# Four chained cross-attention layers on eight cores: whole-array matmuls, single-instruction maxima, and loads and first pieces placed anew

## The chip, the cores and the metric

The kernel runs on the 8 cores of one Trainium2 chip, one batch element to a core, with no exchange between them. A core has TensorE (PE; its weight loads are listed as PEld), VectorE (DVE), ScalarE (ACT), GpSimd (POOL) and the queue of SyncE (SP), from which nearly all DMAs are issued. The metric is the device time of the slowest core in microseconds (us). TensorE's clock has two granted levels in these rows: 1.0 (2.4 GHz) and 0.5 (1.2 GHz).

## The reference, cut to what matters

Four cross-attention layers are applied one after the other to the same 112x320 queries of a batch element; each attends to the same 375x512 context, with its own weights, and adds its result to its input.

```python
x = _L0_xattn_ref(x, ctx, ...)
x = _L1_xattn_ref(x, ctx, boxes, ...)
x = _L2_xattn_ref(x, ctx, ...)
x = _L3_xattn_ref(x, ctx, spatial, ...)
# each layer, with 20 heads of 16 channels:
q = heads(x @ w_q)
k, v = heads(text @ w_k), heads(text @ w_v)
p = softmax(q @ k.T * 0.25)
out = p @ v                       # L0 and L2: one softmax over the first 77 tokens, one over the rest
k2, v2 = heads(ip @ w_k_ip), heads(ip @ w_v_ip)   # small sets of 4 or 8 tokens in L0, L1, L3
out = out + softmax(q @ k2.T * 0.25 (+ mask in L1, + 0.5 * sem in L3)) @ v2
x = x + out @ w_out + b_out
# L3 alone: sem = l2norm(p @ text) . l2norm(ip), which needs text @ text.T
```

## The kernel before

**Pieces.** What depends on the context alone (keys K, values V, the small sets X, the Gram matrix G of layer 3) is cut into "pieces", matmul groups that each fill one PSUM bank of `pieces` and are copied out by ACT. `piece(nth, part)` issues one part of a piece. 320 channels are three tiles: two of 128 and one of 64. The key tiles hold all 375 tokens on the free axis. Keys 0 and 1 are four chunks of 128 context channels, each a 128-wide matmul (L835; L840 for the 77 text tokens in the two-segment layers L0 and L2). Key tile 2 has 64 channels only, and is packed: the first 188 tokens go to array columns 0 to 63 and the others to columns 64 to 127, so one chunk is two matmuls with 64-wide weights (L825, L830). In L1 and L3 the weights of keys 0, 1 and V are split in a high and a low half (fp32r): ACT copies the high part, POOL subtracts for the low part (L1661), and a chunk is three fp32r matmuls (L819); key tile 2 stays plain fp32 there.

**Edges.** A plain fp32 matmul shows as two instructions in the trace. Where 320 is cut as 128+128+64, the last matmul takes 64 rows or 64 columns of the array: in the queries (L890: 3x3 matmuls), the output projection (L1044: 3 matmuls for each of 5 head groups), the small scores (L982), and the last group of query and key selection (L908, L932).

**Scores and maxima.** Queries and keys are repacked in high and low parts into rows of `q_packed` and `k_packed` (ACT, DVE and DMA). For every head, `scores` (L952) makes one 112xT score tile in one of two banks, and DVE takes its negated maximum from PSUM (`max_of`, L1381; two reductions in L0 and L2). After every four heads (one "group", five a layer) `max_parts` on DVE splits the four maxima in two bf16 halves (L1389, L1390), `maxima` on PE transposes them into `misc` with four small bf16 matmuls (L970), and ACT copies them into rows of `q_packed`; only then do the transposed scores (L1000), the exponentials (L1250) and the products with V (L1021) of that group follow. Each layer ends with the projection (L1044), the residual on DVE (L1512) and the next layer's queries (L890).

**Order.** Each engine runs a fixed list. `make_plan` declares steps with an engine, a cost, what they wait for, and a chain (steps of one chain keep the order in which they were added); `Plan.order` then lists the steps of each engine by estimated begin and longest way to the end. All loads share the chain `"load"`, so SP issues them in the order in which the code adds them. Six weight slots are reused: a load waits on SP until the slot's last user is done.

**Opening.** SP loads the context in two halves, each with a half of `L0_kip`, then constants, `L0_k`, `x_t`, `wq`. PE does key tile 0 in full, then the queries between the halves of key tile 1, then key tile 2.

```python
L1389  step(v.tensor_copy(MXP[:, hs, :, 0], src))
L1390  v.tensor_tensor(MXP[:, hs, :, 1], src, MXP[:, hs, :, 0], ALU.subtract).then_inc(parts_ready, 1)
L1661  g_.tensor_tensor(WS[:, l % 2, 1, :, :], W[:, SLOT[SPLIT[l]], :, :], WS[:, l % 2, 0, :, :], ALU.subtract)
```

## Time and profile before

| | |
|---|---|
| runs of the kernel before | 240.52, 241.71, 243.11 us (median 241.71) |
| profiled execution: span of the slowest core (7) | 240.1 us |
| spans of the eight cores in it | 232.7 to 240.1 us |
| busy, core 7 | PE 218.4, PEld 171.5, DVE 135.1, ACT 107.6, POOL 75.9 us |
| mean granted clock, core 7 / core 2 | 0.910 / 0.969 |

The profile is of one execution; its own time is the span of its slowest core, 240.1 us, and the median of the runs shown is 1.6 us above it. The page's slices are 6 us each (240.1 / 40). A PE that is "busy" may be busy at either clock level, so a stage is read from its busy time and its clock together.

### The profile page before, as it was taken

What the parts mean: (1) busy time and instruction counts of PE and PEld (TensorE: products, weight loads), DVE (VectorE), ACT (ScalarE), POOL (GpSimd) and SP (SyncE); (2) the same over time, 40 slices, a digit from 0 to 9 for tenths busy, and PEclk for the clock granted to TensorE, in tenths of its full rate; (3) what the DMA queues carried; (4) which work ended last, traced back from release to release, by engine and by line L of the source; (5) the groups of instructions that cost most, each with busy time, mean ns of one, the idle gap of its engine ahead of it and who ended that gap; (6) DMA issues with size and microseconds to landing.
All of it is one profiled execution on the core that took longest, in us unless ns stands there. A gap on an engine that the chain in (4) does not pass through costs nothing.

```text
span 240.1 us, 4849 instructions; the slowest of 8 cores (232.7 to 240.1 us)
## 1 busy us (share of the span) xinstructions
PE 218.4 (91%) x1778; PEld 171.5 (71%) x1778; DVE 135.1 (56%) x363; ACT 107.6 (45%) x259; POOL 75.9 (32%) x114
## 2 busy tenths in 40 slices
PE   6569999979999999699999967999999989989992
PEld 6257786649878866588778845788888857868771
DVE  3330436765765118778741298684412895497872
ACT  2002763824661058546600664565115767466130
POOL 9970050327440003451200024345000069882000
PEclk9758999965999999956999996599999999999998
DMA  6998663790027299000482870005840000000000
GB/s 177 258 308 293 191 264 114 218 322 8 3 46 165 55 308 333 17 0 3 88 127 58 232 261 3 0 3 106 118 155 2 3 0 0 3 1 3 0 3 24
DMA packets 12215, 25.64 MB, mean 107 GB/s; under 512 B 2320, under 2 KB 3736, under 8 KB 12184
## 3 DMA queue, kind: packets, MB, share of 16 engines
q1 hardware_dynamic: 12032, 25.30, 37.0%
q8 instruction: 15, 0.25, 0.4%
q0 software_dynamic: 160, 0.03, 0.2%
q14 instruction: 8, 0.07, 0.1%
HBM read 20.73 MB, written 0.14 MB: 87 GB/s over the span
## 4 chain that ended last, share of the span: by engine, by line
PE 81%; DVE 10%; DMA 4%; issue 1%; SPq 1%; ACT 1%; DVEq 0%
PE pieces L819 14%; PE scores L952 7%; PE pieces L1096 7%; PE scores_t L1000 7%; PE o_acc L1021 6%; PE misc L890 5%; DMA weights<-in_L_k 4%; DVE neg_max L1381 4%; PE pieces L846 4%; PE scores L1044 4%; PE pieces L835 3%; DVE neg_max_parts L1389 3%; PE pieces L825 2%; PE scores_t L1044 2%; PE pieces L840 2%; DVE neg_max_parts L1390 2%
## 5 line engine op out<-in xcount | busy, mean ns | idle before, releaser
L1381 DVE TENSOR_REDUCE neg_max<-scores 112x1 f32<-112x77 f32 (+2 forms) x120 | 43.6, 407 | 27.1 <-PE scores L952 26.4
L1250 ACT ACTIVATE probs<-scores_t 128x448 f32<-128x448 f32 (+3 forms) x60 | 31.4, 539 | 23.9 <-PE scores_t L1000 23.5
L952 PE MATMUL scores<-k_packed,q_packed 116*112 116x368 f32 (+2 forms) x80 | 32.0, 427 | 2.9 <-DVE neg_max L1381 2.2
L1661 POOL TENSOR_TENSOR parts<-weights,parts 128x1280 fp32r<-128x1280 f32 x6 | 17.4, 2908 | 40.3 <-ACT parts L1159 40.3
L1000 PE MATMUL scores_t<-q_packed,k_packed 116*128 116x224 f32 (+3 forms) x120 | 26.0, 319 | 0.5 <-ACT q_packed L1159 0.5
L1000 PEld LDWEIGHTS scores_t<-q_packed,k_packed 116*128 116x128 f32 (+3 forms) x120 | 21.3, 212 | 4.8 <-issue 3.1
L952 PEld LDWEIGHTS scores<-k_packed,q_packed 116*112 116x112 f32 x80 | 15.2, 197 | 10.8 <-issue 5.3
L633 POOL TENSOR_TENSOR parts<-probs,parts 128x448 fp32r<-128x448 f32 (+1 forms) x12 | 13.6, 1150 | 27.4 <-ACT parts L1159 27.4
L1096 PE MATMUL pieces<-parts,gram 128*128 128x448 f32 (+2 forms) x90 | 21.6, 375 | 0.0
L819 PE MATMUL pieces<-parts,ctx_parts 128*128 128x320 f32 (+4 forms) x120 | 21.1, 319 | 0.0
L1159 ACT ACTIVATE q_packed<-misc 4x224 fp32r<-4x224 f32 x40 | 13.9, 348 | 10.6 <-PE misc L970 9.6
L819 PEld LDWEIGHTS pieces<-parts,ctx_parts 128*128 128x128 f32 (+4 forms) x120 | 17.5, 181 | 1.4
L1021 PE MATMUL o_acc<-probs,v 128*21 128x112 f32 (+3 forms) x480 | 18.2, 292 | 0.0
L1096 PEld LDWEIGHTS pieces<-parts,gram 128*128 128x128 f32 (+2 forms) x90 | 15.5, 183 | 1.8 <-issue 0.2
L1159 ACT ACTIVATE q_packed<-scores_t 52x224 fp32r<-52x224 f32 x40 | 14.1, 352 | 4.6 <-PE scores_t L904 2.9
L835 PE MATMUL pieces<-ctx,weights 128*128 128x290 f32 (+1 forms) x32 | 12.3, 517 | 2.7 <-issue 1.4
L1021 PEld LDWEIGHTS o_acc<-probs,v 128*21 128x21 f32 (+3 forms) x480 | 13.4, 113 | 1.9 <-issue 1.3
L1159 ACT ACTIVATE o_raw<-o_acc 128x224 f32<-128x224 f32 (+1 forms) x20 | 6.1, 305 | 18.2 <-PE o_acc L1021 18.0
L1159 ACT ACTIVATE v<-pieces 128x320 f32<-128x320 f32 (+5 forms) x13 | 5.2, 403 | 18.9 <-PE pieces L819 16.2
L1503 DVE TENSOR_TENSOR weights<-pieces,probs 128x448 f32<-128x448 f32 (+1 forms) x15 | 9.3, 623 | 6.5 <-PE pieces L1096 5.0
L1159 ACT ACTIVATE k_parts<-pieces 128x376 fp32r<-128x376 f32 (+1 forms) x12 | 5.1, 429 | 16.5 <-PE pieces L840 13.1
L890 PE MATMUL misc<-xt,wq 128*128 128x112 f32 (+3 forms) x72 | 12.3, 301 | 0.0
(170 smaller groups left out, 383.5 us busy)
## 6 DMA issues: line engine op xcount, KB each, us to landing
k_packed<-k_parts SPq DMA_DIRECT2D x18, 188.0 KB, 5.0
weights<-in_L_k SPq DMA_DIRECT2D x8, 320.0 KB, 5.9
weights<-in_L_v SPq DMA_DIRECT2D x8, 320.0 KB, 6.7
weights<-in_S_k SPq DMA_DIRECT2D x8, 320.0 KB, 7.3
weights<-in_S_v SPq DMA_DIRECT2D x8, 320.0 KB, 5.0
wq<-in_L_q SPq DMA_DIRECT2D x4, 480.0 KB, 6.7
wo<-in_L_o SPq DMA_DIRECT2D x4, 480.0 KB, 4.0
ctx<-in_ctx SPq DMA_DIRECT2D x4, 375.0 KB, 8.2
```

Of the source, the lines that this page charges most:

```text
L819: last = mm(out, left, right, start=(k == 0 and n == 0), stop=(k == NCK - 1 and n == 2))
L835: last = mm(dst[:, t0:m], w[:, k, 128 * i:128 * i + 128], ct[:, k, t0:m], start=(k == 0), stop=(k == NCK - 1))
L890: last = mm(MI[0:c1, t * SQ:(t + 1) * SQ], WQ[0:k1, k, 128 * t:128 * t + c1], XT[0:k1, k, :], start=(k == 0), stop=(k == NT - 1))
L952: mm(SB_[0:SQ, h % 2, 0:n], QP[0:XROWS, u, half, :], KP[l % 2][0:XROWS, u, 0:n], start=True, stop=True).then_inc(s_ready, 1)
L1000: last = mm(dst[:, t, :, :], KP[l % 2][0:XROWS, 2 * g + t, 128 * c:128 * c + r], QP[0:XROWS, 2 * g + t, :, :], start=True, stop=True)
L1021: last = mm(OT[32 * j:32 * j + VW, lo:lo + SQ], VA[l % 2][0:r, c, GH * g + j, :], PT[G % 3][0:r, c, j * SQ:(j + 1) * SQ], start=(c == 0), ...
L1044: last = mm(out_bank(l, t)[0:c1, 0:SQ], WO[:, g, 128 * t:128 * t + c1], OTN[:, g, :], start=(g == 0), stop=(g == GROUPS - 1 and l < 3))
L1096: last = mm(KVB[0:r, k % 2, 0:GH * SQ], GM[0:rj, a, at:at + r], PTS[0:rj, g % 2, b, j, :], start=(j == 0 and n == 0), stop=(j == i and n = ...
L1159: return nc.scalar.activation(dst, src, ACT.Copy, scale=scale)
L1250: nc.scalar.activation(PT[G % 3][0:r, c, :], ST[0:r, n % 2, 0:GH * SQ], ACT.Exp, scale=SCALE).then_inc(exp_done, 1)
L1381: last = v.tensor_reduce(MX[:, h, s:s + 1], SB_[0:SQ, h % 2, t0:t1], AX.X, ALU.max, negate=True)
L1661: g_.tensor_tensor(WS[:, l % 2, 1, :, :], W[:, SLOT[SPLIT[l]], :, :], WS[:, l % 2, 0, :, :], ALU.subtract).then_inc(w_low, 1)
```

## The change

- **Edges.** All matmuls of queries, projection, small scores, layer 3's value product and the last selections take 128 rows and 128 columns. The 64 extra columns read the next weights in memory (`wide`), padded at the end by a few zeros (`SPILL`); the extra rows hold zeros.
- **Maxima.** `max_of` writes each maximum as fp32r straight into a zeroed tile `MX` laid out for the transpose; `max_parts` and its two DVE instructions are gone; `maxima` is two fp32r matmuls with 66-wide weights in place of four bf16 ones. The packed rows shrink from 116 to 114.
- **Key tile 2** is the last 128 of the 320 channels (half of it repeats tile 1), in one bank with all tokens: whole matmuls, three fp32r products where the layer's weights are split. Its packing takes 6 DMAs a layer in place of 12, and two whole selections of it in L0.
- **Loads** have a chain each instead of a common one, so the plan puts them where their slot becomes free; the assumed rate is 270 in place of 330 GB/s, and several other costs of the plan change.
- **Opening.** SP loads first halves, then `x_t`, constants, `wq`, then second halves, then `L0_k`. PE does the first halves of all three key tiles (the third in the bank `o_acc`), the queries, the second halves, and the text tokens.

On PE, the opening before. `pieces<-ctx,weights` with 290 or 179 tokens are keys from `L0_kip`, with 77 keys from `L0_k`, `misc<-xt,wq` the queries, `scores_t<-q_parts` the query selection:

```order
L835 MATMUL pieces<-ctx,weights 128x290 x4
L840 MATMUL pieces<-ctx,weights 128x77 x4
L835 MATMUL pieces<-ctx,weights 128x290 x2
L890 MATMUL misc<-xt,wq 128x112 x6
L890 MATMUL misc<-xt,wq 64x112 x3
L835 MATMUL pieces<-ctx,weights 128x290 x2
L840 MATMUL pieces<-ctx,weights 128x77 x4
L825 MATMUL pieces<-ctx,weights 64x111
L825 MATMUL pieces<-ctx,weights 64x179
```

and after:

```order
L847 MATMUL pieces<-ctx,weights 128x290 x4
L847 MATMUL o_acc<-ctx,weights 128x290 x2
L899 MATMUL misc<-xt,wq 128x112 x9
L847 MATMUL pieces<-ctx,weights 128x290 x4
L847 MATMUL o_acc<-ctx,weights 128x290 x2
L852 MATMUL pieces<-ctx,weights 128x77 x8
L852 MATMUL o_acc<-ctx,weights 128x77 x4
L913 MATMUL scores_t<-q_parts,select 114x224 x4
L858 MATMUL pieces<-weights,ctx 77x320 x2
```

The matmuls that need `L0_k` (77 tokens) stood second and now stand last of the keys, and the queries stand ahead of every second half.

On DVE, the beginning of layer 1 (residual, low part of the queries, first maxima) before:

```order
L1512 SCALAR_TENSOR_TENSOR xt<-scores,bias,xt 128x112 x2
L1512 SCALAR_TENSOR_TENSOR xt<-scores_t,bias,xt 64x112
L1528 TENSOR_TENSOR q_parts<-misc,q_parts 128x336
L1381 TENSOR_REDUCE neg_max<-scores 112x1 x4
L1389 CAST neg_max_parts<-neg_max 112x8
L1390 TENSOR_TENSOR neg_max_parts<-neg_max,neg_max_parts 112x8
```

and after:

```order
L1512 SCALAR_TENSOR_TENSOR xt<-scores,bias,xt 128x112 x2
L1512 SCALAR_TENSOR_TENSOR xt<-scores_t,bias,xt 64x112
L1528 TENSOR_TENSOR q_parts<-misc,q_parts 128x336
L1389 TENSOR_REDUCE neg_max<-scores 112x1 x13
L1368 TENSOR_TENSOR k_parts<-pieces,k_parts 128x376
L1389 TENSOR_REDUCE neg_max<-scores 112x1 x2
```

The two small instructions after every four maxima are gone (L1389 is now the reduction).

On SP, from the loads for layer 1 to its packed keys, before (`S_k`, `S_v` are weights of the small sets; `wo`, `wq` of projection and queries):

```order
L702 DMA weights<-in_S_v 128x640 x4
L713 DMA wo<-in_L_o 128x960
L713 DMA wo<-in_L_o 128x640
L753 DMA wq<-in_L_q 128x960
L702 DMA weights<-in_L_k 128x640 x2
L702 DMA weights<-in_L_v 128x640 x2
...
L729 DMA k_packed<-k_packed 4x3760 x2
L735 DMA k_packed<-k_parts 16x4x752 x6
L738 DMA k_packed<-k_parts 16x2x188 x12
```

and after:

```order
L741 DMA wo<-in_L_o 128x960
L741 DMA wo<-in_L_o 128x640
L777 DMA wq<-in_L_q 128x960
L726 DMA weights<-in_S_v 128x640 x4
L726 DMA weights<-in_L_v 128x640 x2
...
L726 DMA weights<-in_L_k 128x640 x2
L726 DMA weights<-in_L_kip 128x640 x2
L756 DMA k_packed<-segments 2x10x376 x2
L762 DMA k_packed<-k_parts 16x4x752 x6
L764 DMA k_packed<-k_parts 16x2x376 x6
```

`wo` and `wq` now stand ahead of `S_v`, and layer 2's `L_k` and `L_kip`, which stood behind layer 1's packed keys, ahead of them.

The core of the diff:

```diff
 def split_piece(p):
...
-    return kind == "G" or kind in ("K", "V", "VT") and piece_weights(p)[0] in SPLIT and not (kind == "K" and i == 2)
+    return kind == "G" or kind in ("K", "V", "VT") and piece_weights(p)[0] in SPLIT
...
-        add("SP", "W", SMALL_LAYER.get(name[:2], int(name[1])), name, 1.1, [last], mb, "load")
+        add("SP", "W", SMALL_LAYER.get(name[:2], int(name[1])), name, 1.1, [last], mb, name)
...
+        if l == 0:
+            tiles = [("K", 0, i) for i in range(NT)]
+            for part in range(3):
+                for p in tiles:
+                    piece_part(p, part)
+            for p in tiles:
+                piece_done(p)
...
-        MX = sb("neg_max", [SQ, H, 2])
-        MXP = sb("neg_max_parts", [SQ, H, 2, 2], BF16)
+        MX = sb("neg_max", [SQ, GROUPS, 2, 2, HALF_AT], F32R)
...
+        def wide(flat_weights, k, t):
+
+
+            at = k * C + 128 * t
+            return flat_weights[:, at:at + 128]
...
+        def piece_bank(nth):
+
+            return OT if nth == 2 else KVB[:, nth % 2, :]
...
+        def key_channels(w, k, i):
+
+            at = (0, 128, C - 128)[i]
+            return w[:, k, at:at + 128]
...
-                    c1 = min(128, C - 128 * t)
                     for k in range(NT):
-                        k1 = min(128, C - 128 * k)
-                        last = mm(MI[0:c1, t * SQ:(t + 1) * SQ], WQ[0:k1, k, 128 * t:128 * t + c1], XT[0:k1, k, :],
+                        last = mm(MI[:, t * SQ:(t + 1) * SQ], wide(WQF, k, t), XT[:, k, :],
...
-                pe.wait_ge(parts_ready, GROUPS * l + g + 1)
+
+                pe.wait_ge(max_done, H * l + GH * g + GH)
...
-                for j in range(GH):
-                    t, half = j % 2, j // 2
-                    last = mm(MI[head_rows(half, 0, MROWS), t * SQ:(t + 1) * SQ],
-                              MXP[:, GH * g + j, :, :].rearrange("p s n -> p (s n)"), IDB[:, :],
-                              start=True, stop=True, tile_position=(0, HALF_AT * half))
+                for t in range(2):
+                    last = mm(MI[0:HALF_AT + MROWS, t * SQ:(t + 1) * SQ],
+                              MX[:, g, t, :, :].rearrange("p b r -> p (b r)")[:, 0:HALF_AT + MROWS], IDR[:, :],
+                              start=True, stop=True)
...
-                    c1 = min(128, C - 128 * t)
-                    last = mm(out_bank(l, t)[0:c1, 0:SQ], WO[:, g, 128 * t:128 * t + c1], OTN[:, g, :],
+                    last = mm(out_bank(l, t)[:, 0:SQ], wide(WOF, g, t), OTN[:, g, :],
                               start=(g == 0), stop=(g == GROUPS - 1 and l < 3))
...
-                    last = v.tensor_reduce(MX[:, h, s:s + 1], SB_[0:SQ, h % 2, t0:t1], AX.X, ALU.max, negate=True)
+                    last = v.tensor_reduce(MX[:, h // GH, h % 2, h % GH // 2, s:s + 1], SB_[0:SQ, h % 2, t0:t1], AX.X, ALU.max, negate=True)
```

## Rows read from the trace of the kernel before

**Rows 1.** The page: granted clock in 40 slices; chain by engine.

```profile
PEclk9758999965999999956999996599999999999998
...
PE 81%; DVE 10%; DMA 4%; issue 1%; SPq 1%; ACT 1%; DVEq 0%
```

**Rows 2.** Windows, core 7, layers 1, 2: length, busy PE PEld DVE ACT POOL, PEclk, DMA.

```profile
81.20:128.80 47.60, 44.99 (x391) 34.73 (x391) 27.95 (x65) 22.30 (x57) 9.97 (x13) 0.89 0.42 115
128.80:175.70 46.90, 43.44 (x392) 35.01 (x391) 27.16 (x79) 22.32 (x51) 12.42 (x18) 0.89 0.41 99
```

**Rows 3.** Windows view, layer 1, core 1.

```profile
85.30:126.30 41.00, 40.28 (x391) 30.79 (x390) 22.66 (x65) 22.18 (x57) 10.12 (x13) 1.00 0.47 133
```

**Rows 4.** Windows view, layer 2, core 2.

```profile
127.40:167.90 40.50, 39.42 (x392) 31.93 (x391) 25.07 (x78) 22.22 (x51) 12.54 (x18) 1.00 0.47 115
```

**Rows 5.** Lines by form, DVE, core 7: count, busy us, mean ns, idle before.

```profile
L1389 DVE CAST neg_max_parts<-neg_max 112x8 bf16<-112x8 f32 x20 | 11.6, 580 | 0.6
L1381 DVE TENSOR_REDUCE neg_max<-scores 112x1 f32<-112x367 f32 x20 | 10.2, 536 | 7.2 <-PE scores L952 6.8
...
L1390 DVE TENSOR_TENSOR neg_max_parts<-neg_max,neg_max_parts 112x8 bf16<-112x8 f32 x20 | 7.1, 355 | 0.7
```

**Rows 6.** Timeline, DVE, layer 1, core 7: start, us, instruction.

```profile
97.80 2.52 DVE L1389 CAST neg_max_parts<-neg_max 112x8 bf16<-112x8 f32 x1
```

**Rows 7.** Timeline, POOL, core 7.

```profile
57.91 2.98 POOL L1661 TENSOR_TENSOR parts<-weights,parts 128x1280 fp32r<-128x1280 f32 x1
...
97.40 2.89 POOL L1661 TENSOR_TENSOR parts<-weights,parts 128x1280 fp32r<-128x1280 f32 x1 [1.86 <-ACT parts L1159]
```

**Rows 8.** Waits view, core 7: us in total, times, longest.

```profile
PE misc L970 <- DVE neg_max_parts L1390: 6.5, 4, 2.6
```

**Rows 9.** Timeline, PE, two of these waits; in brackets the idle time before.

```profile
49.24 0.27 PE L970 MATMUL misc<-ident,neg_max_parts 112*4 112x112 bf16 x4 [1.07 <-DVE neg_max_parts L1390]
...
100.58 0.27 PE L970 MATMUL misc<-ident,neg_max_parts 112*4 112x112 bf16 x4 [1.90 <-DVE neg_max_parts L1390]
```

**Rows 10.** Timeline, PE, edges and whole matmuls, core 7.

```profile
114.74 1.02 PE L840 MATMUL pieces<-ctx,weights 128*128 128x77 f32 x8
...
123.00 0.70 PE L1044 MATMUL scores<-o_heads,wo 128*128 128x112 f32 x4
123.63 0.41 PE L1044 MATMUL scores_t<-o_heads,wo 128*64 128x112 f32 x2
123.97 0.70 PE L1044 MATMUL scores<-o_heads,wo 128*128 128x112 f32 x4
...
129.73 2.88 PE L890 MATMUL misc<-xt,wq 128*128 128x112 f32 x18
```

**Rows 11.** Timeline, PE, key pieces: split, packed tile 2, plain.

```profile
62.82 1.18 PE L819 MATMUL pieces<-ctx_parts,parts 128*128 128x368 f32 x6
...
66.85 0.85 PE L825 MATMUL pieces<-ctx,weights 128*64 128x188 f32 x8
...
95.30 1.27 PE L835 MATMUL pieces<-ctx,weights 128*128 128x298 f32 x4
```

**Rows 12.** Timeline, PE, opening, core 7.

```profile
6.43 1.22 PE L835 MATMUL pieces<-ctx,weights 128*128 128x290 f32 x4 [1.31 <-DMA weights<-in_L_kip]
9.08 2.13 PE L835 MATMUL pieces<-ctx,weights 128*128 128x290 f32 x4 [1.43 <-issue]
13.87 1.99 PE L840 MATMUL pieces<-ctx,weights 128*128 128x77 f32 x8 [2.66 <-DMA weights<-in_L_k]
...
25.01 0.56 PE L830 MATMUL pieces<-ctx,weights 128*64 128x77 f32 x6
...
29.01 2.42 PE L846 MATMUL pieces<-weights,ctx 128*128 128x320 f32 x8
```

**Rows 13.** Timeline, SP queue: packed keys of layer 1 and their issue times.

```profile
68.94 6.32 SPq L735 DMA_DIRECT2D k_packed<-k_parts  x6
75.31 7.74 SPq L738 DMA_DIRECT2D k_packed<-k_parts  x12
```

More of the change, by code:

```diff
@@ L131, in only_split @@
 def only_split(name):
-    return name in SPLIT and not name.endswith("_k")
+    return name in SPLIT
 def parts_before(s):
@@ L352, in piece @@
-        done = ("kv", nth, count - 1)
+                 for name in piece_weights(p) if name != "L0_kip"]
+        context = ("ctx", 1, 0) if l else ("first", 0, min(part, 1) if kind == "K" else 1)
+        if kind == "K" and TWO[l]:
+            us = us_pe(MAIN[l] - TXT, 2) if part < 2 else us_pe(TXT, 4)
+        elif kind == "K":
+            us = us_pe(MAIN[l], 2)
+        elif kind in ("V", "VT", "X"):
+            us = us_pe(C, 2)
+        elif kind == "XT":
+            us = us_pe(128, 3, False) + 0.2
+        elif kind == "VR":
+            us = us_pe(C // 2)
+        elif kind == "VW":
+            us = us_pe(C, 3)
+        elif kind == "G":
+            us = us_pe(T - 128 * i, 2)
+        else:
+            us = 0.15
@@ new lines, in piece_part @@
+        wait = loads if kind != "K" or part == count - 1 else loads[:len(loads) - 1]
+        if split_piece(p):
+            us = us_half(T - 128 * i if kind == "G" else C if kind != "K" else MAIN[l], 6)
+            wait, context = [("wl", SPLIT.index(n), 0) for n in piece_weights(p)], ("cl", 0, 0)
+        after = wait + [context] + free
+        if kind == "XT":
+            after.append(bank_user(("X", l, 0)))
+        if kind == "VW":
+            after += [("vbt", l, 0), ("WU", l, 0)]
+        if kind == "VR":
+            after.append(("kc", NTH["X", l, 0], 0))
```

254 lines of the change are left out of this document (101 added, 153 removed).

## The prediction

> **What bounds the kernel now.** I read the slices and the chain of waits first [rows 1]: TensorE holds 81% of the chain, and its clock drops to about half in four places (the opening, and once each in layers 0, 1 and 2). So there are two questions for each stage: how much PE work is queued, and at which clock it runs. The windows by layer answer both. Layer 1 takes 47.60 us on core 7 at a mean clock of 0.89, and 41.00 us on core 1, where the clock stays at 1.00 and PE is busy for 40.28 of it [rows 2, 3]; layer 2 takes 46.90 us on core 7 at 0.89, and 40.50 us on core 2 at 1.00, with PE busy for 39.42 [rows 2, 4]. An undisturbed layer is thus bound by PE work itself, and a disturbed one loses some 6.5 us more.
>
> What disturbs it is read from DVE. The cast L1389 of 112x8 numbers has a mean of 580 ns, more than the reduction L1381 over 367 columns with 536 ns, and its partner L1390 has 355 ns [rows 5]. The timeline shows why: one such cast took 2.52 us from 97.80 to 100.32, while POOL ran the 2.89 us subtraction L1661 from 97.40 to 100.29 [rows 6, 7]. It ends with POOL's instruction. PE waits for it with nothing else to do: four waits of L970 for L1390 make 6.5 us [rows 8], of which 1.07 us ends at 49.24 and 1.90 us at 100.58 [rows 9]. The clock falls within the two slices after these [rows 1].
>
> **The change part by part**, against the profiled execution's own 240.1 us.
>
> *Maxima.* The two bf16 instructions on DVE go (20 pairs, 11.6 + 7.1 us [rows 5]), and with them what POOL can hold up in this chain; the reductions that stay read PSUM, and their 20 of 367 columns average 536 ns although POOL works beside some of them. The four waits of 6.5 us on PE [rows 8] are the direct gain. What is late next is the reduction itself, which PE needs two heads back; some of the idle time may come back there. An fp32r result of this reduction is not in the trace; its price lies between nothing (below nothing it cannot be: the same reduction stays) and, if the stride or type cost as much as the low cast at its disturbed mean, 0.58 us for each. I take nothing, the nearest row being the same reduction with a plain result. The transpose becomes 2 whole fp32r matmuls in place of 4 small ones; L970's four take 0.27 us [rows 9], and two fp32r matmuls of L819's kind take 0.39 us (2/6 of 1.18 [rows 11]), so at most +0.1 us for each of 20 groups; I take zero, since the new ones have 112 columns in place of 368. Sum: -6.5 us, from -5 to -8.
>
> *The clock.* What does a drop cost beyond the wait ahead of it? Layer 1: 47.60 - 41.00 = 6.6 us [rows 2, 3], less the wait of 1.90 us: 4.7 us. Layer 2: 46.90 - 40.50 = 6.4 us [rows 2, 4], less the longest wait of 2.6 us [rows 8]: 3.8 us. Layer 0 has no undisturbed core; I give its drop the mean, 4.2 us. That is 12.7 us in all. In the two undisturbed layers PE had no such wait, so with the waits gone most drops should go. But the wait ahead of layer 0's drop is only 1.07 us, the first scores of every layer stay sparse on PE, and the slowest of eight cores counts. I take two of the three: -8 us, from 0 to -12.
>
> *Edges.* Eight whole matmuls with 77 columns take 1.02 us, drain included [rows 10], which I read as a pitch of 0.11 us. In the projection a group starts every 0.97 us (123.00, 123.97), of which the four whole instructions hold 0.63 and the two narrow ones 0.34 [rows 10]; six at 0.11 make 0.67. So a change of array shape costs about 0.15 us each way, and a group saves 0.30. Five groups in each of layers 0 to 2 lie on PE's path in a row; of layer 3's, two do, and three stand beside the closing chain of small steps and gain nothing: 17 x 0.30 = 5.1 us. The queries take 2.88 us for 18 instructions [rows 10]; 18 x 0.11 + 0.25 of drain is 2.2, so 0.65 us for each of layers 1 to 3 (layer 0's are counted in the opening): 2.0 us. The small scores lose two shape changes in each of three layers, 0.9 us. Sum: -8 us, from -5 to -9, the lower end if a chain on DVE or ACT takes the path over. The spilled columns cost nothing by themselves.
>
> *Third key tile whole.* A part of it is now 8 narrow instructions in 0.85 us; whole, it is 4 in 1.27 us, or 6 split ones in 1.18 us [rows 11]. So +0.4 us for each of two parts in layers 0 and 2, +0.4 for their 77 text tokens (8 instructions, 1.02 us [rows 10] against 0.56 and some for the packed ones [rows 12]), and +0.33 for each of two parts in layers 1 and 3: 2 x 1.2 + 2 x 0.66 = 3.7 us by whole durations. Successors cover the drain of some 0.2 us in each, and the two selections in layer 0 get simpler, so I take +3, from +2 to +4. The copy and the low part double from 188 to 376 columns on ACT and DVE, beside other work. The packing on SP falls from 12 issues in 7.74 us to 6 [rows 13]; PE did not wait for it, so it counts zero.
>
> The Trainium skill speaks against this part: "TensorEngine Tiling (Array Packing)", section Theoretical Speedup, gives up to twice the speed for an operand of 64 columns or fewer packed side by side. By it the whole tile would cost up to 0.85 us a part instead of 0.4, some +7 us in all, and the forecast would be 4 us higher. The trace does not bear that out: the whole matmuls hold PE for half as long again, not twice.
>
> *Opening.* The first halves land at 6.43, the second at 9.08, `L0_k` at 13.87 [rows 12]; the second halves' 695 KB took 2.65 us. In between now come `x_t`, constants and `wq`, by their shapes 168 + 147 + 480 = 795 KB, 3.0 us at that rate: queries can start near 9.5 us, second halves near 12.1 to 14, text weights near 15 to 17. PE has 12 + 12 + 24 instructions of keys: at full clock 3 x 1.22 = 3.7 us for a half [rows 12], 3 x 1.02 = 3.1 for the text [rows 10]. From the second half's landing: 12.1 + 3.7 + 3.1 = 18.9 us, or 20.8 with the later landing, against 25.57 before (25.01 + 0.56 [rows 12]). The first V piece stood 3.4 us after that, at 29.01; with all five query selections now in between, 4.2 us: 23.1 to 25, and up to 29 if the clock is low throughout, as 2.13 against 1.22 us for the same four instructions shows. I take 24.5: -4.5 us, from 0 to -6.
>
> *Order and loads.* The plan moves key pieces of layer 2 into layer 1's scores and those of layer 3 into layer 2's. I take zero for it, from -2 to +4. On SP, `wo` and `wq` pass ahead of `S_v`, 800 + 480 KB or 4.9 us at the rate above, while PE reaches the X piece that needs it some pieces after the first V piece; I count that as covered, and it costs the difference if not.
>
> Sum: -6.5 - 8 - 8 + 3 - 4.5 = -24 us, so 216.1 us for a profile like this one. The median of the runs lies 1.6 us above it: **217.7, say 218 us**.
>
> **The rivals.** *The clock drops stay*, or move: the gaps come back as waits for the reduction, or the opening. For it: layer 0's drop followed a wait of 1.07 us only, and drops have other places on other cores. Against: layers 1 and 2 each have a core without wait and without drop. Then the clock term is 0 and the opening about -2: 218 + 8 + 2.5 = 228 us.
>
> *All drops vanish and the new order fills the gaps*: -12.7 for the clock and -2 for the order, 218 - 4.7 - 2 = 211 us, down to 207 with the other terms at their good ends.
>
> *Lighter PE, another bound*: half of the edges' gain and of the waits return on DVE and ACT, and the drops stay. DVE is busy 27.16 of 46.90 us in layer 2 [rows 2], which leaves room, so this is small: 228 + 4 + 3 = 235 us.
>
> *Slower than before*: SP's queue. Layer 1's packed keys now stand behind the loads `L_k` and `L_kip` of layer 2, which wait on SP for POOL's low parts of layer 1's weights to be done. In the trace the second of these ends at 60.89 [rows 7], and packed keys were issued from 68.94 [rows 13]. Behind the wait come 4 load issues, 2 for the marks and 12 for the keys, at about 0.65 us (7.74 / 12) 12 us, and about 5 us to land: 61 + 17 = 78 us. Layer 1 opened at 81.20 [rows 2] and would open some 10 us earlier now, with its queries and their packing still ahead of its first scores, so that the keys would land just about when they are wanted. Every us by which POOL is later is one lost, in each of the layers that repeat this. It decides once the second low part ends past 63 us on a shortened time line; to turn the sum it would have to hold each of layers 1 to 3 by over 8 us: 243 us or more.
>
> **How the numbers follow.** Forecast (clock partly mended, 212 to 224): 0.57. Drops stay (224 to 231): 0.22. All vanish (205 to 212): 0.13. Another bound (231 to 239): 0.05. Slower (over 242): 0.03. Range 208 to 230 us, which leaves out about half of the third case's lower end, the top of the second, and the last two. A measurement of this kernel can tell about 1% from no change; between 239.3 and 244.1 I see 0.03. So faster 0.94, within 1% 0.03, slower 0.03.
>
> **What would show it.** Right: no DVE instruction over 1 us between scores and maxima; PE rows of the maxima without a wait over 0.5 us; PEclk at 9 in the slices of layers 1 and 2 on most cores; a projection group every 0.67 us; 18 query instructions in 2.2 us; first V piece near 24.5 us. Wrong: waits of the same size in front of `scores` on the reduction L1389, reductions well over 0.54 us, or SP waiting for POOL while layer 1's first scores wait for packed keys. A clock that falls without any wait on PE ahead of it would make the clock term wrong.

## The result, and the profile after

The changed kernel takes 0.858 of the time before (95% interval 0.849 to 0.867): 206.7 and 208.5 us in two executions, and a profiled one of 210.38 us with a span of 208.5 us on its slowest core (4). On the 241.7 us that the forecast started from, that is 207.4 us, just below its range (208 to 230) and 11 us below its 218. A second set, on another chip, gave less: 209.3 and 211.6 us, where the kernel before took 237.2 to 240.3, a ratio of some 0.88. Executions in which some cores of a die ran longer at a lower clock (by some 20 us) are left out of the comparisons; of the changed kernel's they were more than half, so each time below rests on one to four executions.

The page of the changed kernel, core 4: granted clock in 40 slices of 5.2 us, and the chain by engine.

```profile
PEclk9995999999999999999999999999999999999797
...
PE 78%; DVE 8%; issue 4%; ACT 4%; DMA 3%; SPq 1%; POOL 1%; DVEq 0%; ACTq 0%
```

Of the four drops of [rows 1] the one in the opening is left, and a small one near the end is new. The windows of layers 1, 2 and 3 on core 0, whose clock stays up, and layer 3 on core 7 (columns as in [rows 2]):

```profile
66.00:105.80 39.80, 39.73 (x392) 33.76 (x391) 21.76 (x54) 24.28 (x60) 12.88 (x14) 1.00 0.57 150
105.80:145.80 40.00, 40.00 (x415) 37.26 (x413) 23.21 (x72) 22.57 (x57) 9.61 (x17) 1.00 0.30 69
145.80:201.30 55.50, 46.70 (x392) 39.33 (x391) 34.62 (x86) 29.43 (x67) 20.33 (x18) 1.00 0.06 18
```

```profile
146.50:204.90 58.40, 49.59 (x393) 41.59 (x391) 34.85 (x86) 29.48 (x67) 20.21 (x18) 0.92 0.06 18
```

On core 0 PE is busy nearly all the time in layers 1 and 2 (39.73 of 39.80 and 40.00 of 40.00 us). Layer 3 has fewer matmuls than before: its window on core 7 of the kernel before, with the opening and layer 0 above it, reads:

```profile
0.00:82.20 82.20, 73.73 (x551) 56.41 (x552) 40.05 (x123) 31.90 (x76) 33.20 (x65) 0.88 0.59 176
176.60:240.10 63.50, 56.37 (x450) 45.44 (x448) 39.94 (x98) 31.11 (x75) 20.34 (x18) 0.98 0.05 17
```

By stage (opening and layer 0, layers 1, 2, 3): core 7 took 82.2 / 47.5 / 46.9 / 63.5 us before and takes 66.8 / 39.8 / 39.9 / 58.4 now; core 0 takes 66.0 / 39.8 / 40.0 / 55.5.

What answers to [rows 5] and [rows 10] on core 7, first DVE's reduction by form, then PE's timeline (projection, queries):

```profile
L1389 DVE TENSOR_REDUCE neg_max<-scores 112x1 fp32r<-112x367 f32 x20 | 10.1, 536 | 7.4 <-PE scores L954 7.2
```

```profile
102.58 0.61 PE L1045 MATMUL scores<-o_heads,wo 128*128 128x112 f32 x4
103.02 0.39 PE L1045 MATMUL scores_t<-o_heads,wo 128*128 128x112 f32 x2
...
106.59 2.16 PE L899 MATMUL misc<-xt,wq 128*128 128x112 f32 x18
```

The reduction costs 536 ns with an fp32r result as with a plain one, the projection's groups start every 0.67 us (101.91, not shown, and 102.58), and 18 query instructions take 2.16 us. The opening, to be held against [rows 12], on core 7 and on core 4:

```profile
6.64 3.30 PE L847 MATMUL pieces<-ctx,weights 128*128 128x290 f32 x8 [1.92 <-DMA weights<-in_L_kip]
...
11.34 2.16 PE L899 MATMUL misc<-xt,wq 128*128 128x112 f32 x18
13.79 2.19 PE L847 MATMUL pieces<-ctx,weights 128*128 128x290 f32 x8 [0.30 <-issue]
...
23.02 2.38 PE L858 MATMUL pieces<-weights,ctx 128*128 128x320 f32 x8
```

```profile
15.75 4.21 PE L847 MATMUL pieces<-ctx,weights 128*128 128x290 f32 x8 [3.85 <-issue]
...
27.92 2.38 PE L858 MATMUL pieces<-weights,ctx 128*128 128x320 f32 x8
```

On core 7 the first whole V piece starts at 23.02 us in place of 29.01. On seven cores it starts at 22.2 to 23.2 (before: 27.0 to 33.0), but on core 4 at 27.92, where it stood at 26.57 before. There the second half of `L0_kip`, issued at 3.56, lands at 15.66; PE waits 3.85 us for it, and the clock is down from 14.9 to 21.7. SP's queue on core 7, which [rows 13] showed before:

```profile
45.24 1.13 SPq L726 DMA_DIRECT2D weights<-in_L_k  x2
51.57 0.80 SPq L726 DMA_DIRECT2D weights<-in_L_kip  x2
...
55.08 5.27 SPq L762 DMA_DIRECT2D k_packed<-k_parts  x6
60.69 4.18 SPq L764 DMA_DIRECT2D k_packed<-k_parts  x6
```

### The profile page after: what moved, and what is told of

Its sections match the earlier page's. It is cut to its first block, busy times and chain, and to the rows that moved or that the text cites. A ratio compares the mean times of both kernels' runs of the same rounds, so it can differ in the third digit from the quotient of the medians.

```text
span 208.5 us, 4654 instructions; the slowest of 8 cores (201.3 to 208.5 us)
## 1 busy us (share of the span) xinstructions
PE 191.9 (92%) x1710; PEld 164.4 (79%) x1710; DVE 122.3 (59%) x329; ACT 108.2 (52%) x259; POOL 75.4 (36%) x108
## 4 chain that ended last, share of the span: by engine, by line
PE 78%; DVE 8%; issue 4%; ACT 4%; DMA 3%; SPq 1%; POOL 1%; DVEq 0%; ACTq 0%
PE pieces L843 15%; PE pieces L1097 10%; PE scores L954 6%; PE scores_t L1002 6%; PE o_acc L1023 5%; PE pieces L847 5%; PE pieces L858 4%; PE misc L899 4%; PE scores L1045 3%; DMA wq<-in_L_q 3%; PE pieces L863 2%; PE pieces L852 2%; ACT q_packed L1160 2%; PE scores_t L1045 2%; PE scores_t L913 2%
## 5 line engine op out<-in xcount | busy, mean ns | idle before, releaser
L1389 DVE TENSOR_REDUCE neg_max<-scores 112x1 fp32r<-112x77 f32 (+2 forms) x120 | 43.1, 406 | 24.0 <-PE scores L954 23.6
L954 PE MATMUL scores<-k_packed,q_packed 114*112 114x368 f32 (+2 forms) x80 | 27.2, 371 | 1.0 <-ACT q_packed L1160 0.8
L1002 PE MATMUL scores_t<-q_packed,k_packed 114*128 114x224 f32 (+3 forms) x120 | 23.3, 289 | 1.2 <-ACT k_packed L1234 0.8
L1002 PEld LDWEIGHTS scores_t<-q_packed,k_packed 114*128 114x128 f32 (+3 forms) x120 | 19.0, 185 | 4.1 <-issue 2.6
L847 PE MATMUL pieces<-ctx,weights 128*128 128x298 f32 (+1 forms) x40 | 13.2, 473 | 5.1 <-issue 3.9
L954 PEld LDWEIGHTS scores<-k_packed,q_packed 114*112 114x112 f32 x80 | 13.5, 175 | 5.1 <-issue 2.8
L1023 PE MATMUL o_acc<-probs,v 128*21 128x112 f32 (+3 forms) x480 | 15.4, 260 | 0.0
L1160 ACT ACTIVATE q_packed<-misc 2x224 fp32r<-2x224 f32 x40 | 13.9, 347 | 2.7 <-PE misc L972 1.8
L1160 ACT ACTIVATE q_packed<-scores_t 50x224 fp32r<-50x224 f32 x40 | 14.1, 351 | 2.2 <-PE scores_t L913 1.2
L843 PE MATMUL pieces<-ctx_parts,parts 128*128 128x368 f32 (+1 forms) x72 | 14.5, 336 | 0.0
L847 PEld LDWEIGHTS pieces<-ctx,weights 128*128 128x128 f32 x40 | 8.3, 218 | 7.5 <-issue 5.4
```

What stands on the lines that cost most here:

```text
L843: last = mm(out, left, right, start=(k == 0 and n == 0), stop=(k == NCK - 1 and n == 2))
L847: last = mm(dst[:, t0:m], key_channels(w, k, i), ct[:, k, t0:m], start=(k == 0), stop=(k == NCK - 1))
L954: mm(SB_[0:SQ, h % 2, 0:n], QP[0:XROWS, u, half, :], KP[l % 2][0:XROWS, u, 0:n], start=True, stop=True).then_inc(s_ready, 1)
L1002: last = mm(dst[:, t, :, :], KP[l % 2][0:XROWS, 2 * g + t, 128 * c:128 * c + r], QP[0:XROWS, 2 * g + t, :, :], start=True, stop=True)
L1023: last = mm(OT[32 * j:32 * j + VW, lo:lo + SQ], VA[l % 2][0:r, c, GH * g + j, :], PT[G % 3][0:r, c, j * SQ:(j + 1) * SQ], start=(c == 0), ...
L1160: return nc.scalar.activation(dst, src, ACT.Copy, scale=scale)
```

## The experiments

The theory at the start: POOL holds DVE's bf16 pair, PE waits, the clock falls; edges, opening and the rest add their terms. The rival: the drops come from sparse work, and the gain lies elsewhere. A summary first. "Cores with a drop" counts the cores whose granted clock has a stretch at 0.5 inside layers 0 / 1 / 2 / 3 (opening and last steps left out); the mean span is over the eight cores of the profiled execution, whose own time can lie outside the second column. The runs were made on several chips, on which the kernel before took 237 to 244 us; two or three us between two rows are therefore not resolved.

| kernel | time, us | mean span | cores with a drop |
|---|---|---|---|
| before | 240.5 to 243.1 | 235.4 | 8 / 5 / 7 / 0 |
| b_max: before + new maxima | 220.4, 221.0, 222.3 | 216.7 | 0 / 3 / 1 / 0 |
| b_pool4: before, POOL in quarters | 234.4, 236.3, 236.9 | 232.3 | 6 / 8 / 5 / 1 |
| b_max_wide: b_max + edges | 216.4 to 217.9 (4) | 210.6 | 0 / 6 / 4 / 0 |
| b_mw_chain: that + load chains | 214.7 to 217.8 (4) | 210.7 | 0 / 5 / 0 / 7 |
| after | 206.7, 208.5 | 204.5 | 0 / 0 / 0 / 6 |
| a_pair: after, old maxima | 227.6, 229.7 | 220.3 | 7 / 3 / 4 / 8 |
| a_narrow: after, old edges | 217.5 | 215.4 | 0 / 0 / 0 / 8 |
| a_kt2: after, packed key tile | 224.8, 226.0 | 220.4 | 8 / 8 / 0 / 8 |
| a_kt2s: same, order of after | 218.9, 221.0, 221.1 | 216.1 | 7 / 8 / 0 / 8 |
| a_kt2_pool4: a_kt2, POOL in quarters | 217.8, 220.1 | 213.5 | 6 / 5 / 2 / 7 |
| a_plain2: after, third tile plain | 220.8 | 212.2 | 0 / 6 / 0 / 8 |
| a_chain: after, one load chain | 218.9, 220.4 | 212.5 | 6 / 1 / 4 / 4 |
| a_open: after, old opening | 215.8, 216.9 | 212.2 | 4 / 0 / 0 / 7 |
| a_late: after, Gram pieces late | 206.3, 207.7 | 203.0 | 0 / 0 / 1 / 1 |
| a_late_open2: that, other opening | 206.3, 205.3 | 202.5 | 0 / 0 / 2 / 1 |

### The pair on DVE

**b_max**, the maxima alone in the old kernel, order of every engine kept:

```diff
-                step(v.tensor_copy(MXP[:, hs, :, 0], src))
-                v.tensor_tensor(MXP[:, hs, :, 1], src, MXP[:, hs, :, 0], ALU.subtract).then_inc(parts_ready, 1)
...
+                    last = v.tensor_reduce(MX[:, h // GH, h % 2, h % GH // 2, s:s + 1], SB_[0:SQ, h % 2, t0:t1], AX.X, ALU.max, negate=True)
```

> The kernel before with the maxima alone changed: each maximum written as fp32r into the layout for the transpose, the two bf16 instructions gone, the order on every engine kept step for step. Theory (POOL holds the two SBUF instructions, PE waits for them, and the clock falls after these waits): the four waits of 6.5 us go and with them the drops of layers 0 to 2, each 10.2 us at half clock, so 5.1 us of full-clock time; 241.7 - 6.5 - 12.7 to 15 = 220 to 222.5 us, with PEclk at 9 in layers 1 and 2. Rival (the drops come from the sparse PE work at the start of a layer's scores): only the waits go, about 235 us, and the drops stay or move.

Ratio 0.903 (0.888 to 0.918). On core 7 the 6.5 us of [rows 8] are gone, and the longest wait for DVE in the scores is 0.4 us. Its layers 1 and 2:

```profile
PE scores L950 <- DVE neg_max L1382: 1.3, 4, 0.4
```

```profile
78.70:119.00 40.30, 39.77 (x382) 31.05 (x381) 21.20 (x54) 22.06 (x57) 10.16 (x13) 1.00 0.45 135
119.00:158.40 39.40, 38.45 (x382) 32.34 (x381) 22.45 (x68) 22.12 (x51) 12.49 (x18) 1.00 0.44 118
```

On core 7 the theory holds in mechanism and size: layers 1 and 2 take 7.3 and 7.5 us less than in [rows 2], with the lists of all engines as before. Three cores still have a drop in layer 1 and one in layer 2; b_pool4 shows more of them.

**a_pair**, the other way round: the pair back in the changed kernel, behind every fourth maximum.

```diff
                 last.then_inc(max_done, 1)
+                if h % GH == GH - 1:
+                    max_parts(l, h // GH)
```

> The changed kernel with the old maxima put back: a bf16 pair on DVE behind every fourth maximum, four small bf16 matmuls, packed rows 116; the order on every engine is that of the changed kernel. Theory: waits on PE for the pair of 1 to 2.6 us come back and drops of 10 us behind them; 207.4 + 6.5 + 12.7 = 226 us, and at least 218. Rival (the waits are worth only themselves, or the new order lets POOL work elsewhere): 208 to 214 us with no drop.

It costs 19 to 23 us (227.6 and 229.7 against 206.7 and 208.5), and the wait that answers to [rows 8] is back on core 7:

```profile
PE misc L974 <- DVE neg_max_parts L1401: 7.4, 4, 2.4
```

**b_pool4** keeps the pair and cuts POOL's instruction:

```diff
-                    g_.tensor_tensor(WS[:, l % 2, 1, :, :], W[:, SLOT[SPLIT[l]], :, :], WS[:, l % 2, 0, :, :], ALU.subtract).then_inc(w_low, 1)
+                    for k in range(NCK):
+                        last = g_.tensor_tensor(WS[:, l % 2, 1, k, :], W[:, SLOT[SPLIT[l]], k, :], WS[:, l % 2, 0, k, :], ALU.subtract)
+                    last.then_inc(w_low, 1)
```

> The kernel before with the bf16 pair kept and POOL's low part of a weight (2.9 us in one instruction) cut into four instructions of a quarter each; order kept. Theory (a cast is held until the POOL instruction beside it ends): no cast lasts over about 0.9 us, PE's waits for the pair shrink below 1 us each and the drops of layers 1 and 2 mostly go; 225 to 230 us. Rival (the pair is slow whenever POOL is at work, or it waits for something else that coincides): casts of 2.5 us stay and the time stays near 241 us.

Ratio 0.960 (0.933 to 0.988). The casts are freed as expected: DVE's timeline, and POOL's beside it with four quarters of 0.83 us, on core 7:

```profile
100.36 0.88 DVE L1389 CAST neg_max_parts<-neg_max 112x8 bf16<-112x8 f32 x1
101.28 0.78 DVE L1390 TENSOR_TENSOR neg_max_parts<-neg_max,neg_max_parts 112x8 bf16<-112x8 f32 x1
```

```profile
99.53 3.33 POOL L1662 TENSOR_TENSOR parts<-weights,parts 128x320 fp32r<-128x320 f32 x4 [4.99 <-ACT parts L1159]
```

PE's waits for the pair fall from 6.5 to 2.2 us on core 7, 0.9 at most. But most cores still have drops, mostly shorter ones (3.4 or 6.8 us, where layers 0 and 2 mostly had 10.2), so that the mean span falls by 3 us and the time by 5 to 10, and not by the 12 to 17 expected. In layers 0 and 2 the clock fell behind waits of 0.3 to 0.5 us. In layer 1 it fell without any: on all eight cores PE is busy in at least 9.92 of the 10 us before. So it is on cores 0, 3, 4 and 5 of the kernel before and on three cores of b_max. Core 0 of the kernel before, the 10 us ahead of the drop and the drop itself (columns as in [rows 2]):

```profile
81.40:91.40 10.00, 10.00 (x79) 6.24 (x79) 4.24 (x10) 6.42 (x21) 0.60 (x2) 1.00 0.86 305
91.40:94.80 3.40, 3.40 (x13) 2.28 (x13) 2.04 (x6) 2.51 (x5) 1.46 (x3) 0.50 0.69 275
```

PE's work there is narrow: pieces of the small sets with 32 array columns, the 64-wide edges, single scores. So for layer 1's drop the rival, sparse work, fits on most cores, and the pair's wait on core 7 alone. Cores 1, 2 and 6 run the same list without a drop; what in it makes the clock fall is not shown.

### The edges

**a_narrow** puts the narrow edges back in the changed kernel; **b_max_wide** adds the whole ones to b_max. In both the order is kept.

```diff
-                        last = mm(MI[:, t * SQ:(t + 1) * SQ], wide(WQF, k, t), XT[:, k, :],
...
+                        last = mm(MI[0:c1, t * SQ:(t + 1) * SQ], WQ[0:k1, k, 128 * t:128 * t + c1], XT[0:k1, k, :],
...
```

> The changed kernel with the narrow edges put back (queries, projection, small scores, value products of layer 3, query selection of the third tile), order and costs kept. Theory (a change of array shape costs PE about 0.15 us each way): +8 us as forecast, a projection group at 0.97 us and the queries at 2.8 us; 215 us. Rival (the shape change costs nothing by itself, and the gain of the whole edges lies in the order): under +3 us, 207 to 210 us.

> The kernel before with the fp32r maxima and the whole edges, nothing else; order, loads, opening and packed key tile as before. If the parts add up: 220.5 - 8 to 10 = 210 to 212 us. Rival 1 (edges gain only where the new order fills PE): 215 us or more. Rival 2 (key tile, opening and order are worth nothing together): 207 us.

a_narrow is 9 to 11 us slower, with the queries back at 2.88 us, a group at 0.97 and layers 1 and 2 at 42.40 and 43.00 us; the shape change is real. In b_max_wide core 1, with no drop in layers 1 and 2, spans 204.2 us, against 213.9 on core 0 of b_max (no drop either): 9.7 us, 2.1 to 2.7 in each layer. (Core 7 of b_max has no drop either and spans 218.6, as its layer 0 is 4.7 us longer; the 7.0 us of layers 1 to 3 are the same against both.) Yet the time fell by 4 us at most: the ratio is 0.906 after 0.903 on b_max's chip. Ten times a core's clock fell in layers 1 and 2 (four times in b_max). On five of the six cores with a drop in layer 1, PE waits 1.4 to 3.7 us for layer 2's `L_kip` where the clock falls. On core 5, PE's timeline and SP's queue show it:

```profile
87.93 1.45 PE L840 MATMUL pieces<-ctx,weights 128*128 128x298 f32 x4 [2.16 <-DMA weights<-in_L_kip]
```

```profile
67.13 7.41 SPq L743 DMA_DIRECT2D k_packed<-k_parts  x12
74.58 1.36 SPq L719 DMA_DIRECT2D wo<-in_L_o  x2
76.11 0.33 SPq L758 DMA_DIRECT2D wq<-in_L_q  x1
76.48 1.13 SPq L708 DMA_DIRECT2D weights<-in_L_k  x2
77.66 1.12 SPq L708 DMA_DIRECT2D weights<-in_L_kip  x2
```

A layer that PE gets through faster reaches layer 2's key pieces before their weights, which SP issues behind layer 1's packed keys. The second half of that `L_kip` lands at 87.80. In the changed kernel the same load is issued at 51.57 on core 7, ahead of the packed keys. The time was that of rival 1; its reason is half right, as core 1 has the whole gain without the new order.

### The third key tile

**a_kt2** packs it again and lets the plan order everything anew; **a_kt2s** packs it in the changed kernel's own order; **a_plain2** keeps it whole in that order, but plain fp32 in layers 1 and 3, read from the weight itself; **a_kt2_pool4** is a_kt2 with POOL in quarters (edit as in b_pool4). The packed matmul of a_kt2 and a_kt2s, and the edit of a_plain2:

```diff
+                            last = mm(dst[p0:p0 + 64, d0:d0 + hi - lo], w[:, k, 256:C], ct[:, k, lo:hi],
+                                      start=(k == 0), stop=(k == NCK - 1), tile_position=(0, p0))
```

```diff
-                if split_piece(p):
+                if split_piece(p) and not (kind == "K" and i == 2):
...
-                if before and only_split(before):
+                if before and only_split(before) and not before.endswith("_k"):
                     sp.wait_ge(w_low, SPLIT.index(before) + 1)
```

> The changed kernel with the third key tile packed again (64 columns, two halves of the tokens side by side, plain fp32 in every layer, 12 packing DMAs a layer); the plan orders it anew by its cost. Theory of the forecast (a whole tile costs PE 3 us more than a packed one): 3 us faster, 204.5 us. Rival (the shape changes around the packed tile cost as much as its half columns save): 207 to 208 us, no difference. By a whole tile at twice the packed one's time it would be 7 us faster, 200.5 us.

> The changed kernel with the third key tile packed again, as in the run before, but with the order of the changed kernel kept step for step on every engine. Theory (the 17 us lost with the packed tile in a new order came from where POOL's low parts fell beside DVE's small steps, not from the tile): 204.5 to 209 us, with no wait of PE over 1.5 us on a reduction. Rival (the packed tile itself costs it, by its shape changes or the later freeing of the weight slot): 215 us or more.

> The changed kernel, order kept, with its third key tile whole but in plain fp32 from the weight itself in layers 1 and 3, so that SP can load the slot anew only when PE is done with the tile. Theory (with the packed tile in this order, PE waited 8.3 us in layer 1 since SP's later loads stood behind that slot): layer 1 gets the same wait, over 5 us, 214 to 219 us. Rival (the twelve packing DMAs of the packed tile were the cause): layer 1 as in the changed kernel, 207 to 209 us.

> The kernel with the packed third key tile in its own order (224.8 us), and POOL's low part of a weight cut in four instructions. Theory (POOL held the softmax steps of the small sets on DVE for 2.7 and 4.6 us, the reductions behind them came late, PE waited 2.4 and 3.5 us and the clock fell): these two steps last under 1.3 us, the waits fall below 1 us, drops of layers 0 and 1 mostly go; 212 to 217 us. Rival (the order or the tile is at fault): 222 to 225 us.

The forecast's +3 us for the whole tile had the wrong sign: all four kernels, in which the tile is packed or plain, are 9 to 19 us slower. It is not the matmuls. Layer 2's window has 39.90 us in a_kt2s (core 2) and 40.00 in the changed kernel (core 0), both with PE busy throughout and the same pieces but for the tile's form. In a_kt2s and a_plain2 the time goes in layer 1. PE, ACT and SP of a_kt2s, core 2:

```profile
93.59 0.72 PE L1026 MATMUL scores_t<-q_packed,k_packed 114*111 114x224 f32 x2 [8.29 <-ACT probs L1275]
```

```profile
91.84 1.27 ACT L1184 ACTIVATE parts<-weights 128x1280 fp32r<-128x1280 f32 x1 [9.54 <-DMA weights<-in_L_v]
```

```profile
64.23 0.81 SPq L730 DMA_DIRECT2D weights<-in_L_k  x2
65.08 0.91 SPq L730 DMA_DIRECT2D weights<-in_L_kip  x2
...
82.34 1.80 SPq L730 DMA_DIRECT2D weights<-in_L_v  x2
```

Read backwards: PE waits for an exponential, which stands on ACT behind the high part of layer 2's `L_v` (layer 2's V weights are split as well), which waits for its load, which SP issued at 82.34 and not at 73.77 as on this core of the changed kernel, since all of SP's list stood behind `L_k` at 64.23 (45.47 there): that slot's last user was PE with the plain tile, and no longer POOL's low part. a_plain2 shows that the packing is not to blame: a whole tile, 6 issues, and the same wait on core 5, at 5.17 us:

```profile
90.17 0.71 PE L1002 MATMUL scores_t<-q_packed,k_packed 114*111 114x224 f32 x2 [5.17 <-ACT probs L1251]
```

So the split form of the third tile is what counts: with it POOL's low part, and not PE, is the last user of the weight slot. My expectation for a_kt2s (204.5 to 209 us) missed; its rival was right, by the slot and not by shape changes.

a_kt2 has its own cause on top. Its new order puts POOL's low parts beside DVE's softmax of the small sets. DVE, POOL and PE, core 1:

```profile
94.50 4.59 DVE L1482 TENSOR_TENSOR small_scores<-small_scores,box_mask 112x160 f32<-112x160 f32 x1
```

```profile
93.16 5.75 POOL L1686 TENSOR_TENSOR parts<-weights,parts 128x1280 fp32r<-128x1280 f32 x2
```

```profile
100.31 0.65 PE L981 MATMUL scores<-k_packed,q_packed 114*112 114x368 f32 x1 [3.52 <-DVE neg_max L1416]
```

The reduction that PE waits for is not slow, it is queued behind a held instruction. The quarters took 5 to 8 us off, as a_kt2_pool4 shows, but not by that step: on four cores it ran 5.4 to 5.5 us there, until the last of eight quarters in a row was done. So the theory of that run is half right.

### The place of loads and pieces

**a_chain** puts the loads of layers 1 to 3 back in one chain; **b_mw_chain** gives b_max_wide the chains of its own.

```diff
-        add("SP", "W", SMALL_LAYER.get(name[:2], int(name[1])), name, 1.1, [last], mb, name)
+        add("SP", "W", SMALL_LAYER.get(name[:2], int(name[1])), name, 1.1, [last], mb, "load")
```

> The changed kernel with the weight loads of layers 1 to 3 back in one common chain, so that SP issues them in the order of the code; the plan is made anew. Forecast: the place of the loads is worth nothing (-2 to +4), 207 us. Rival 1 (the moved loads are what lets the pieces of layer 3 go into layer 2): 3 to 6 us slower, 211 to 213 us, the split pieces back in layer 3. Rival 2 (the free slots fill SP with waits): faster, 204 us.

> The kernel before with the fp32r maxima, the whole edges and the loads in chains of their own; packed key tile and opening as before, the plan made anew with the old costs. In the run without the chains PE waited 1.4 us for layer 2's L_kip in layer 1's scores and the clock fell there. Theory (the place of the loads is what is worth the time that the forecast put at zero): the wait for L_kip goes, the drops of layer 1 go with it, 206 to 211 us. Rival (packed tile and old opening hold the time): 215 to 218 us, with other waits in front of the drops.

a_chain costs 10 to 14 us, which the forecast put at zero. The plan makes its order anew, and the trace has one held DVE step in layer 0 on every core (core 0: L1403, 3.57 us at 50.87, beside three POOL instructions in a row, the last one 2.93 us from 51.38), a wait of PE of 1.81 us at 56.45 behind it, and drops on six cores from about 58 on. So the 10 to 14 us are the price of that order, holds included, and not of the place of the loads alone. In b_mw_chain layer 1 gets better (37.2 to 38.6 us on six cores), but layer 2 takes 41.5 us and layer 3 starts with a drop on seven cores, so the theory that the loads alone hold the time fell. What of it is the packed tile and what the old opening was not tried apart.

**a_late** keeps the Gram pieces out of layer 2, so that they fill PE's waits at the start of layer 3 (first edit below); **a_late_open2** loads the second halves ahead of `wq` as well (second edit); **a_late_pool4** is a_late with POOL in quarters.

```diff
+        if kind == "G":
+            after.append(("Q", 3, 0))
```

```diff
+    add("SP", "first", 0, 1, 0.9, [], half, "load")
     add("SP", "WQ", 0, 0, 0.5, [], 1.9, "load")
-    add("SP", "first", 0, 1, 0.9, [], half, "load")
```

> The changed kernel with one rule more in the plan: the Gram pieces of layer 3 come after layer 3's queries on PE, not in layer 2. Theory (layer 3 opens with nothing to fill PE's waits of 0.96 and 0.80 us, and the clock falls behind these on cores 2, 6 and 7): the waits are filled, the drop near 152 us goes, and the slowest core gains 2 to 5 us; 203 to 205 us. Rival (layer 2 was filled by these pieces and waits now, or they push the products with the Gram matrix back): 207 to 210 us.

> The changed kernel with the Gram pieces in layer 3 and POOL's low parts cut in four; a try at a faster version than the changed one. Theory: the one hold that is left on DVE (2.5 us at a sum of layer 0) shrinks, but PE does not wait for it: 206 to 208 us, no difference. Rival: layer 0 gains 1 to 2 us on all cores, 204 to 205 us.

> The changed kernel with the Gram pieces in layer 3 and the second halves of context and L0_kip loaded ahead of wq, with the queries behind them on PE; a try at a faster version. Theory (on the slowest cores PE waits 2 to 4 us for the second halves and the clock falls behind it): no wait over 1 us before the text keys, layer 0 at 53 us on all cores, 203 to 205 us. Rival (the opening is bound by what must be loaded in all, and wq or L0_k is waited for in its place): 206 to 209 us.

a_late: the drops near 152 us are gone (two cores have 3.4 us at the layer's start), mean span 203.0 against 204.5, time 206.3 and 207.7 (ratio 0.860, 0.843 to 0.878): the same, and not the 203 to 205 expected. On cores without a drop layer 3 takes 56.8 us with the Gram pieces and 55.5 without, layer 2 38.8 and 40.0, so where these pieces stand is worth nothing by itself. a_late_pool4 took 206.0 us in one execution: no difference. a_late_open2 did not reach its 203 to 205 us either. It and the changed kernel were timed once more on one chip:

> The changed kernel itself, beside the next one on the same chip. Theory (its drops in layer 3 and its wait for the second halves are what the version below takes away): 206.5 to 208.5 us, drops in layer 3 on most cores, slowest span 206 to 208 us. Rival (these differ from run to run): 205 to 206 us and no drop.

> The version with the Gram pieces in layer 3 and the second halves loaded ahead of wq, timed more often. Theory: mean span of the cores 2 us below that of the changed kernel, 203.5 to 206.5 us. Rival: no difference that can be measured, 206 to 208 us.

The changed kernel took 209.3 and 211.6 us, the other 205.3, with mean spans of 205.2 and 202.7 us. The spans differ by 2 to 2.5 us in both pairs of runs; that the time does is likely and not shown, with so few executions.

### The opening

**a_open** puts the old opening back (both halves first, `wq` behind `L0_k`, keys tile by tile):

```diff
     add("SP", "first", 0, 0, 1.6, [], half, "load")
+    add("SP", "first", 0, 1, 0.9, [], half, "load")
+    add("SP", "const", 0, 0, 0.5, [], 0.5, "load")
+    add("SP", "W", 0, "L0_k", 1.1, [], 655360 / 270e3, "load")
     add("SP", "x", 0, 0, 0.5, [], 0.6, "load")
-    add("SP", "const", 0, 0, 0.5, [], 0.5, "load")
     add("SP", "WQ", 0, 0, 0.5, [], 1.9, "load")
-    add("SP", "first", 0, 1, 0.9, [], half, "load")
-    add("SP", "W", 0, "L0_k", 1.1, [], 655360 / 270e3, "load")
...
-            for part in range(3):
-                for p in tiles:
-                    piece_part(p, part)
```

> The changed kernel with the old opening: both halves of context and L0_kip first, then constants, L0_k, x_t and wq on SP, and on PE the key tiles one after the other as the plan puts them. Forecast: the new opening is worth 4.5 us (0 to 6), so 212 us here, with the first whole V piece near 27.5 us. Rival (layer 0's first scores wait for the packing chain on ACT and DVE, not for PE): 207 to 209 us.

Ratio 0.899 (0.882 to 0.916), 7 to 10 us slower. On core 0 the first whole V piece stands at 27.58 us against 22.20, and layer 1 begins at 73.3 us against 66.0. The forecast's mechanism is confirmed on most cores, its 4.5 us were too small. The plan orders the rest anew here too: four cores have a drop in layer 0, behind a wait of 1.5 us for DVE's `small_probs`, and layers 1 and 2 take 38.0 and 41.6 us.

## Why the prediction missed

By stage on core 7, beside the forecast's own terms (the waits, all three drops in full, edges, the key tile at its 3.7 us, opening):

| stage | fell by, us | by the terms |
|---|---|---|
| opening and layer 0 | 15.4 | 10.4 |
| layer 1 | 7.7 | 8.4 |
| layer 2 | 7.0 | 7.4 |
| layer 3 | 5.1 (core 0: 8.0) | 1.8 |

So layers 1 and 2 came near to their price, once the drops are counted whole; the rest of the miss lies in layer 0 and layer 3.

**Maxima, right.** The four waits went whole (-6.5 us), the reduction did not become slower (536 ns), and PE's waits for it fell from 2.2 to 1.3 us in b_max, where some were expected to come back.

**The clock, mis-sized.** "I take two of the three: -8 us" is the step that failed first. In the changed kernel no core has a drop in layers 0 to 2. With the full 12.7 us the terms give 240.1 - 6.5 - 12.7 + 1.6 = 222.5 us for the maxima alone, and b_max measured 220.4 to 222.3 (its ratio of 0.903 makes 218 of 241.7). That this sum fits is partly luck: 12.7 us is read from core 7, where all three drops follow the pair's waits, while on four other cores layer 1's drop follows none. "A clock that falls without any wait on PE ahead of it would make the clock term wrong" was the forecast's own sign, and it stood in the trace before the change. The reason given for caution, that sparse scores could keep a drop, was good: b_max and b_max_wide have drops without the pair. Why the changed kernel has none in layer 1, with PE as busy as in b_max, is not shown.

**Edges, right.** -8 us forecast; 9.7 us between cores without a drop, 9 to 11 us when taken back. Group and queries came out at 0.67 and 2.16 us as worked out (0.67 and 2.2).

**Third key tile, wrong in sign.** "+3, from +2 to +4" counted the matmuls one by one and missed both what surrounds them and the slot. Whole costs PE nothing that layer 2's window shows, and the split form frees the slot of `L_k` by POOL's low part, 19 us earlier on SP than in a_kt2s. The sentence on the Trainium skill, "TensorEngine Tiling (Array Packing)", section Theoretical Speedup (up to twice the speed for 64 columns), would have gone further astray: no run here shows a gain of the packed tile.

**Opening, mis-sized.** 24.5 us was forecast for the V piece; 22.2 to 23.2 came on seven cores, 27.92 on core 4, where the second halves landed at 15.66 and not by 14. Taken back, the new opening was worth 7 to 10 us, not 4.5.

**Order and loads, open.** "I take zero for it, from -2 to +4": taking the chains back costs 10 to 14 us, though with an order that has its own hold and drops. The move of pieces out of layer 3 is not it, as a_late shows. Layer 3 without a drop took 63.4 us before, 60.3 in b_max, 58.1 in b_max_wide and 55.5 in the changed kernel: the maxima gave 3.2 us there, of which the terms had 0.9, the edges 2.2 of 1.55, and the last 2.5 had no term at all. Six cores pay some of it back with a drop in layer 3, which no step foresaw.

**The rivals.** "All drops vanish and the new order fills the gaps", 211 us down to 207, given 0.13, is nearest to what happened; its drops went, its filled gaps are not shown to be worth anything. The slower one did not come near: POOL's second low part ends at 51.54 us here and not at 61, and the packed keys are all issued at 64.87, 8.5 us ahead of layer 1's first scores at 73.4.

**The terms do not add.** Taken back singly, the five parts (maxima, edges, key tile in the same order, opening, chains) cost about 21, 10, 13, 9 and 12 us, some 65 in all, where the change gave 34. Four of them open waits of 1 to 8 us ahead of new drops in layers 0 to 2; the narrow edges make the drops of layer 3 longer (10 to 14 us on all cores, 3 to 10 on six in the changed kernel).

## What to carry to other kernels

Where a clock can fall, price a change by what is left in a stage to bring the fall, not by the sum of its parts: waits of 0.3 to 0.5 us kept drops in b_pool4, and layer 1's narrow work kept one with no wait at all. Look at every core before you name the cause of a drop; the slowest one can be the exception. A stage that gets shorter can run into a load that used to come in time, as b_max_wide did. Look for small DVE instructions that last as long as a POOL instruction beside them, and take them out of PE's chain or give them a PSUM source. For a buffer that is loaded again, ask which engine is its last user before counting the instructions.

## What the runs showed of the hardware

DVE steps with two inputs in SBUF, and the bf16 cast, are held until the POOL instruction beside them ends: 0.88 us beside a quarter of 0.83, 2.5 us beside 2.9, 3.57 beside three in a row, 4.59 beside two. The 120 reductions from PSUM never took over 0.546 us, and steps with one fp32 input in SBUF passed too: the small sets' maxima took 0.32 us at most and the reciprocals of 128x112 0.86 beside the same POOL instructions. The Trainium skill, "SBUF — State Buffer", section "SBUF: two separate sides", calls the port pair of the two engines an exclusive lock, held for the whole instruction by whichever starts first, against DVE instructions with two SBUF inputs or in a 2-port mode. The trace agrees. Beyond that, the step of 5.46 us stayed held from one of POOL's quarters to the next, eight of them, while the casts of b_pool4 came through after one; what decides between the two is not shown.

TensorE's granted clock fell from 1.0 to 0.5 with PE busy in all of the 10 us before (core 0 of the kernel before, at 91.4 us), on narrow matmuls.

An fp32r result written with a stride by the reduction costs nothing (536 ns both ways).
